# Recurrence: the rows of an x or b transfer go to every third partition instead of 16 in a row

## What was changed

The 48 rows of a half keep their number and their contents but change places. Before, row r of window w (16 rows each) lay at partition 16 w + r of its half; now it lies at 3 r + w. The x transfers write with a step of three partitions, the b transfers write the partitions that belong to the same rows, and the host builds `pick_mask` for the new places. The two matmul operands are permuted alike, so the contraction over the 48 rows is the same sum.

```diff
-SPANS = [(0, 16, 0), (16, 16, 1), (32, 8, 2), (40, 8, 0)]
+SPANS = [(0, 0, 16, 0), (1, 0, 16, 1), (2, 0, 8, 2), (2, 8, 8, 0)]
...
                 for dh in range(2):
-                    for first, count, pb in SPANS:
+                    for w, first, count, pb in SPANS:
+                        rows = slice(64 * dh + len(WINDOWS) * first + w, 64 * dh + len(WINDOWS) * (first + count), len(WINDOWS))
                         src = d["bparts"][pb:pb + 1, bass.ds(GP * p, GP), positions]
-                        sp.dma_start(b_rows[64 * dh + first:64 * dh + first + count, par].rearrange("b g t c -> b g (t c)"),
+                        sp.dma_start(b_rows[rows, par].rearrange("b g t c -> b g (t c)"),
                                      over(src.rearrange("o g t c -> o g (t c)"), [count, GP, TB * P])).then_inc(b_loaded[par], 16)
                 for dh in range(2):
                     src = d["xparts"][dh, bass.ds(3 * GB * GP * p, 3 * GB * GP), positions].rearrange("(g r) t c -> r g (t c)", g=GP)
                     for w, slot in enumerate(WINDOWS):
-                        rows = slice(64 * dh + 16 * w, 64 * dh + 16 * w + 16)
+                        rows = slice(64 * dh + w, 64 * dh + KR, len(WINDOWS))
                         sp.dma_start(x_rows[rows, par], src[GB * slot:GB * slot + 16]).then_inc(x_loaded[par], 16)
...
         for half in range(2):
-            pick_mask[64 * half + b:64 * half + KR:GB, b] = 1.0
+            for window in range(len(WINDOWS)):
+                for row in (b, b + GB):
+                    pick_mask[64 * half + len(WINDOWS) * row + window, b] = 1.0
```

## The program it belongs to

```python
# 64 batches, S = 128 positions, d_inner = 1024, d_state = 16
Bm, Cm, dt = jnp.split(xn @ W_xproj.T, 3, axis=-1)
dt = jnp.tanh(dt @ W_dt.T + b_dt) * 0.01
Ad = 1.0 + dt * A
Bd = Bm * jnp.minimum(jnp.linalg.norm(xn, axis=-1, keepdims=True), 1.0)
def step(h, inputs):
    ad, bd, xt, ct = inputs
    h = jnp.clip(h * ad[:, :, None] + bd[:, :, None] * xt[:, None, :], -10.0, 10.0)
    yt = jnp.einsum('bd,bdh->bh', ct, h)
    return (h, yt)
_, ys = jax.lax.scan(step, h0, (Ad..., Bd..., xn..., Cm...))
y = ys.transpose(1, 0, 2) + D * xn
```

## Baseline

| what | before |
|---|---|
| time, median of 3 runs | 3939.57 us |
| the profiled execution's own time | 3941.66 us |
| its span | 3940.0 us |
| VectorE, state updates L860 (1024) | 1297.6 us busy |
| TensorE, outer products L786 (2048) | 404.7 us busy |
| GpSimd, masking of b L749 (128) | 271.1 us busy |
| transfers `sc_x_rows<-xparts` (384 of 256 KB) | median 8.9 us from issue to landing |
| DMA queue q1 (all that SyncE issues), packets | 243152 |

### Profiler output for the unedited kernel

One profiled execution on the slowest core, in us unless ns is written; L12 is line 12 of the kernel. 1 busy time (PEld: TensorE's weight loads), 2 busy tenths in 40 slices (PEclk: granted clock), 3 DMA queues, 4 the chain that ended last, 5 costly groups with the idle time before them and its releaser, 6 DMA issues. The chain is left out here.

```text
span 3940.0 us, 67683 instructions
## 1 busy us (share of the span) xinstructions
PE 3668.5 (93%) x22080; PEld 2199.3 (56%) x22120; DVE 2970.8 (75%) x3486; ACT 1396.2 (35%) x3618; POOL 1545.9 (39%) x1324
## 2 busy tenths in 40 slices
PE   8999998469999999999999799979999999999997
PEld 4555555423323332332333578867777777777776
DVE  5999999779989998998999655545665565656564
ACT  3666666301111111111111111114555555555554
POOL 2888888444445444445444400002122212221221
PEclk9999998579999999999999899989999999999999
DMA  3344433589988898987988666653323332223221
GB/s 130 145 152 158 150 148 139 160 150 188 196 171 179 183 186 165 198 172 171 186 174 179 252 237 238 243 196 87 97 94 88 94 97 93 88 90 100 91 77 54
DMA packets 296096, 590.64 MB, mean 150 GB/s; under 512 B 62048, under 2 KB 111824, under 8 KB 277968
## 3 DMA queue, kind: packets, MB, share of 16 engines
q1 hardware_dynamic: 243152, 487.29, 47.3%
q10 hardware_dynamic: 47616, 83.91, 7.6%
q0 software_dynamic: 5120, 16.78, 1.1%
HBM read 400.12 MB, written 187.70 MB: 149 GB/s over the span
## 5 line engine op out<-in xcount | busy, mean ns | idle before, releaser
L860 DVE CUSTOM_DVE_ANT_0 sc_state<-sc_state,sc_bx_ps,sc_kc 128x1024 f32<-128x1024 f32 x1024 | 1297.6, 1338 | 50.0 <-PE sc_bx_ps L786 47.4
L812 PE MATMUL sc_y_ps<-sc_state,sc_c_cols 128*32 128x512 f32 x4088 | 552.4, 613 | 0.0
L786 PEld LDWEIGHTS sc_bx_ps<-sc_x_rows,sc_b_rows 48*128 48x128 bf16 x2048 | 98.3, 93 | 702.0 <-DVE sc_state L860 441.5
L786 PE MATMUL sc_bx_ps<-sc_x_rows,sc_b_rows 48*128 48x512 bf16 x2048 | 404.7, 392 | 77.9 <-DMA sc_x_rows<-xparts 37.1
L258 PE MATMUL fr_xr_ps<-fr_xT,win 128*128 128x512 f32 x1024 | 463.7, 596 | 3.1 <-DVE fr_conv L297 1.0
L1490 ACT ACTIVATE at_probs<-at_scores,at_less 128x128 f32<-128x128 f32 x1024 | 362.2, 402 | 83.2 <-DVE at_less L1601 83.2
L892 ACT ACTIVATE sc_gate<-sc_gate_ps 128x512 f32<-128x512 f32 x128 | 76.5, 598 | 865.6 <-issue 624.6
L297 DVE SCALAR_TENSOR_TENSOR fr_conv<-fr_xr_ps,conv_w,fr_conv 128x508 f32<-128x508 f32 (+2 forms) x384 | 284.6, 741 | 75.3 <-ACT fr_conv L354 66.2
L258 PEld LDWEIGHTS fr_xr_ps<-fr_xT,win 128*128 128x128 f32 x1024 | 195.9, 191 | 211.8 <-issue 208.3
L1234 POOL TENSOR_TENSOR scales<-scales,at_x 128x512 f32<-128x512 f32 x64 | 81.3, 1270 | 501.3 <-DVE scales L1621 501.3
L749 POOL TENSOR_TENSOR sc_b_rows<-sc_b_rows,sc_mask 112x1024 bf16<-112x1024 bf16 x128 | 271.1, 2140 | 15.5 <-DMA sc_b_rows<-bparts 15.3
(11 more groups left out here) (257 smaller groups left out, 7192.7 us busy)
## 6 DMA issues: line engine op xcount, KB each, us to landing
sc_x_rows<-xparts SPq DMA_DIRECT2D x384, 256.0 KB, 8.9
xparts<-fr_parts SPq DMA_DIRECT2D x384, 128.0 KB, 1.7
dx<-fr_dx SPq DMA_DIRECT2D x64, 512.0 KB, 2.6
sc_dx<-dx SPq DMA_DIRECT2D x256, 128.0 KB, 11.2
gate<-sc_gate ACTq DMA_DIRECT2D x128, 256.0 KB, 9.6
y<-sc_y ACTq DMA_DIRECT2D x256, 128.0 KB, 6.1
me_y<-y SPq DMA_DIRECT2D x32, 1024.0 KB, 9.2
me_gate<-gate SPq DMA_DIRECT2D x64, 512.0 KB, 7.0
```

What stands on the lines that cost most here:

```text
L786: mm = pe.matmul(bx_ps[g][:, dh * 512:(dh + 1) * 512], b_rows[rows, par, g, t], x_rows[rows, par, g, t * 512:(t + 1) * 512], start=True, s ...
L812: mm = pe.matmul(y_ps[t // 4][rows, :], c_cols[:, at_par, g, t], state[:, t % 2, g, dh * 512:(dh + 1) * 512], start=t % 4 == 0, stop=t % 4 ...
L860: op = nc.vector._custom_dve(bass.dve_ops.TENSOR_ADD_SAT, out=state[:, t % 2, g], in0=state[:, 1 - t % 2, g], in1=bx_ps[g][:], s0=kc[:, pa ...
```

## On the chip

Run time stayed within half a per cent, up by 0.41%.

The kernel became slower: 3955.95 us, median of 5 runs (3954.81 to 3959.77), against 3939.57 us, a ratio of 1.0041 with a 95% interval of 1.0027 to 1.0056. The profiled execution took 3955.95 us with a span of 3954.3 us, 14.3 us more than that of before.

A forecast was written before the change was run, and what follows sets the result against it. The prediction took VectorE's gapless updates to bound the recurrence, leaving 78.5 us of waits. About 6 us at the start plus 7 us at seven restarts, 13 to 14 off 3939.57 us, gave 3926 us, range 3908 to 3940.

The forecast's parts named there:

- VectorE sets the pace, only about 78.5 us of waits can change: Recurrence: VectorE's 1024 updates run without a gap, busy 1297.6 us; faster transfers can buy only part of 78.5 us idle.
- The change moves no bytes and adds no transfer or packet; only the destination changes: Row transfers: same rows of the same length, with 16 neighbouring destination partitions becoming 16 spread over 48; no time given.
- The sum: Whole kernel: about 6 us saved at the first update plus 7 us at seven restarts, together 13 to 14 of 3939.57.
- Scattered x lands faster, worth 13 to 14 us: x transfers: neighbouring partitions limit them to 131 GB/s; twice the rate saves about 6 us at the start, restarts 7 us.
- An emptier queue shortens the restarts: Seven restarts of the eight-block loop, TensorE standing still 5.14 or 6.64 us: 1 us off each, 7 us.
- The strongest way to slower is that scattered rows land a third slower: Steady blocks: DMA work grows about 3 us past VectorE's pace, 64 blocks lose nearly 1 us each, about 3998 us; slower 0.06.

## Review

### Why the prediction was wrong

**The main cause.** The change made SyncE's issue of a transfer dearer: 699 instead of 318 ns for one of b, 580 instead of 326 ns for one of x, 14 of them one after the other in a block, 4.6 us together. The b issues come first, so x goes out 3 us later, and all that follows x later still, while TensorE needs x within the 20.3 us of a block. The time is lost where the loop of eight unrolled blocks starts again. At the first of the seven restarts TensorE now waits for x, which costs nearly 5 us. At the six later ones it waits for the transfer of a 16 KB piece of its program, which now starts 4.48 us into the stall on the mean instead of 2.75; there the waits grew by 9.7 us. A longer issue makes such a loss by itself: with every row left in place and a 128-byte transfer put ahead of each of the 14 issues, the kernel took 3995.82 us, 58 us more than before.

**"VectorE sets the pace, only about 78.5 us of waits can change": right.** Its updates took 1297.6 us before and 1297.9 us after; the waits around them grew by 14.5 us, and that is the loss of 14.3 us in the profiled spans (16.4 us between the medians).

**"The change moves no bytes and adds no transfer or packet; only the destination changes": the step that failed.** It is true of bytes and packets (243152 on SyncE's queue either way), and from it the prediction took the issue to be free of change. The sum had no term for SyncE at all. The profile of before had the 318 and 326 ns and showed that b is issued ahead of x; that a stepped destination makes them 699 and 580 could not be read there, but how little time x had to spare could: for the block ahead of the first restart the last x transfer was issued at 972.3 us and had landed by 985.1 us at the latest (at most 12.8 us to landing), about 1 us ahead of the weight load at 986.3 us that uses it.

**"Scattered x lands faster, worth 13 to 14 us": right in kind.** With x alone scattered, and b left in a row so that the products are of other rows, the kernel took 3926.53 us, 11 us less than before, by chance the predicted time. The terms were mis-sized: 6 us were expected at the start, from a doubled rate, and 3.2 came (the first update waited 17.00 instead of 20.16 us); 1 us was expected at each of seven restarts, but the first had no stall to shorten, and TensorE's waits at the six later ones fell from 29.6 to 22.5 us. In the full change the start gained 0.3 us, because x was issued 3 us later there.

**"An emptier queue shortens the restarts": reversed in the full change.** The DMA engines did become emptier (0.80 instead of 0.90 occupied between 960 and 1140 us), and the six later restarts still grew from 29.6 to 39.3 us. What fits is what SyncE has queued just ahead of the restart, not how full the engines are on the mean. Before, SyncE had issued the last of `dx` at 1314.7 us, 8 us ahead of the restart at 1323; after, at 1326.7 us, 1 us ahead of the restart at 1328. There the instruction packet, the 16 KB piece of the program, started 2.2 us into the stall before and 4.1 us after, and TensorE went on 1.7 and 1.8 us after it had landed. With the 1 MB of `x_raw` moved out of that place, the packet started 3.55 us into the stall on the mean instead of 4.48, the waits fell to 34.1 us and the time to 3949.07 us. The Trainium skill ("Runtime: NRT & Kernel Launch", Instruction fetch mechanics) says that a taken branch out of the loaded code has to fetch its target by DMA before it goes on; the trace agrees at the six later restarts, where TensorE goes on only 1.7 to 2.1 us after such a packet has landed. At the first restart the kernel before shows neither a stall nor an extra packet; why that one goes without was not looked for.

**"The strongest way to slower is that scattered rows land a third slower": the wrong mechanism.** They landed faster (median 7.2 instead of 8.9 us). Its price was also low: a third more on the 12 us that the prediction gave a block's x is 4 us, not 3. The way to slower was the engine that issues, which the prediction had not looked at.

**How the halves add up.** x scattered alone: -11 us. b scattered alone: +46 us, with TensorE waiting 23.0 us for x, 22 times. Both: +16 us, with only 3.6 us of waits for x, since x that lands in 7 us makes good most of what its late issue costs, except at the restarts. Small transfers in front of b, which cost SyncE nearly the same 3 us while b stays in a row, take the kernel with scattered x from 3926.53 to 3946.95 us, 20.4 of the 29.4 us that scattered b costs there; with x in a row they cost 30 of the 46 us. So about two thirds come with the issue time ahead of x. The last third stays open: that b itself is written scattered, when in the stretch each b transfer goes out, or the 0.2 us a block by which the small transfers fell short of the delay of scattered b (6.4 against 6.6 us from the first issue to the first x) could make it, and no run parted these.

### What to carry to other kernels

Price a changed access pattern twice: what the transfer takes, and what its issue takes on the engine that issues it, times the issues that stand ahead of the transfer that is waited for. Where small and large transfers share an issuing engine, change the pattern only of the large ones where the kernel allows it: x alone gained 11 us, x and b together lost 16. Here it does not, since b must lie on the partitions of its x; the kernel with x alone scattered pairs rows that do not belong together and shows the time only. A low mean DMA share says nothing about a loop restart; look at what was issued in the few microseconds ahead of it.

### What the hardware showed that was not expected

- A destination that steps over three partitions costs SyncE about twice the issue time, 580 to 699 instead of 317 to 329 ns, for the same number of instructions and packets; in each run it was found exactly on the transfers that had the step. The Trainium skill ("DMA: Bandwidth & Descriptors", Issuing engines are not separate DMA queues) calls the time to initiate a DMA usually small beside the DMA itself; for one transfer the trace agrees (0.58 of 7.2 us), for fourteen in a row it doesn't (11 of a block's 20.3 us).
- Sixteen neighbouring partitions were not the main limit of the x transfers: with full DMA engines they moved 131 GB/s into neighbours and 147 GB/s into every third partition, far from the 397 GB/s of other transfers. The rest of that limit was not looked for.
- A restart of the unrolled loop waits for its program: in the later six restarts of each of the eight kernels, TensorE went on 1.7 to 2.1 us after a 16 KB packet on the instruction queue q8 had landed. The packet itself takes 1.0 to 1.4 us; it started between 1.0 us (x alone scattered) and 7.0 us (small transfers ahead of all 14 issues) into the stall.
